# Reordering the start of an attention and feed-forward kernel: first weight block before the layer norm weights, activation table loaded at once, the fourth x tile loaded among the first blocks

**Profile.** How to read it: one execution, slowest core, us unless ns; L and a number is a source line. 1 busy time by engine, 2 the same in 40 slices (tenths; PEclk the granted TensorE clock), 3 DMA queues, 4 the chain that set the end, 5 groups by cost and what they waited for, 6 DMA issues and landing times.

```text
span 1704.4 us, 35146 instructions
## 1 busy us (share of the span) xinstructions
PE 1669.9 (98%) x12506; PEld 1487.4 (87%) x12506; DVE 845.7 (50%) x1650; ACT 669.0 (39%) x1276; POOL 385.1 (23%) x266
## 2 busy tenths in 40 slices
PE   6999999999999999999999999999999999999999
PEld 6999999998888888887788877788889999999998
DVE  5878888873333333335777777611112332333342
ACT  4676767663343333434555555412112121111110
POOL 0020404042112321133333333311212221111110
PEclk9999999999999999999999999999999999999999
DMA  8886767662223232234344333343435536333341
GB/s 245 264 290 211 242 214 243 212 194 99 105 98 111 99 118 95 107 111 137 117 132 146 111 111 119 110 156 125 168 132 135 145 104 125 95 110 113 91 123 51
DMA packets 176067, 243.46 MB, mean 143 GB/s; under 512 B 86492, under 2 KB 102876, under 8 KB 175460
## 3 DMA queue, kind: packets, MB, share of 16 engines
q1 hardware_dynamic: 175972, 242.15, 45.2%
HBM read 178.90 MB, written 63.20 MB: 142 GB/s over the span
## 4 chain that ended last, share of the span: by engine, by line
PE 94%; DMA 3%; ACT 1%; issue 1%; DVE 1%; SPq 0%; ACTq 0%; DVEq 0%
PE acc L806 56%; PE acc L665 14%; PE wps L806 7%; PE xps L922 2%; PE xps L644 2%; PE xps L791 2%; PE xps L905 2%; PE xps L780 2%; PE xps L736 2%; PE wps L711 2%; DMA x_in<-in_x 2%; PE wps L644 1%; DMA wc_raw<-in_L_cond_weight 1%; PE wps L654 1%; PE xps L727 1%
## 5 line engine op out<-in xcount | busy, mean ns | idle before, releaser
L806 PE MATMUL acc<-w_hi,act_hi 128*128 128x512 f32 (+1 forms) x1280 | 499.1, 390 | 3.5 <-DVE c_sum L1189 1.4
L806 PE MATMUL acc<-w_lo,act_hi 128*128 128x512 f32 (+1 forms) x1280 | 488.9, 382 | 0.0
L806 PE MATMUL acc<-w_hi,act_lo 128*128 128x512 f32 (+1 forms) x1280 | 488.6, 382 | 0.0
L1441 POOL TENSOR_TENSOR act_lo<-act_raw,act_hi 128x1024 fp32r<-128x1024 f32 x91 | 229.5, 2522 | 777.5 <-ACT act_hi L1007 777.5
L665 PE MATMUL acc<-wc,x_st 128*128 x2048 | 307.6, 297 | 1.4 <-DVE wc L1160 0.7
L806 PEld LDWEIGHTS acc<-w_hi,act_hi 128*128 128x128 f32 x1280 | 241.2, 188 | 51.1 <-issue 6.2
L806 PEld LDWEIGHTS acc<-w_hi,act_lo 128*128 128x128 f32 x1280 | 241.0, 188 | 45.7
L806 PEld LDWEIGHTS acc<-w_lo,act_hi 128*128 128x128 f32 x1280 | 241.4, 189 | 42.1
L665 PEld LDWEIGHTS acc<-wc,x_st 128*128 128x128 f32 x2048 | 268.1, 189 | 7.6 <-issue 3.5
L1275 DVE TENSOR_SCALAR nat<-acc 128x512 f32<-128x512 f32 x64 | 44.3, 692 | 246.7 <-PE acc L806 246.7
L1435 POOL TENSOR_TENSOR c_sum<-c_sum,c_part 128x256 f32<-128x256 f32 x64 | 69.3, 1083 | 309.0 <-DVE c_sum L1189 309.0
(11 more groups left out here) (152 smaller groups left out, 2426.7 us busy)
## 6 DMA issues: line engine op xcount, KB each, us to landing
wc_raw<-in_L_cond_weight SPq DMA_DIRECT2D x128, 256.0 KB, 4.2
x_tr<-xT_d SPq DMA_DIRECT2D x96, 256.0 KB, 3.4
act_raw<-cT_d SPq DMA_DIRECT2D x48, 512.0 KB, 3.9
gl_st<-g_d SPq DMA_DIRECT2D x64, 136.5 KB, 2.7
x_in<-in_x SPq DMA_DIRECT2D x32, 256.0 KB, 4.7
xT_d<-x_tr SPq DMA_DIRECT2D x32, 256.0 KB, 3.9
cT_d<-cT_sb SPq DMA_DIRECT2D x64, 128.0 KB, 3.6
w_raw<-in_L_attn_w_qkv SPq DMA_DIRECT2D x16, 512.0 KB
```

What stands on the lines that cost most here:

```text
L806: last = nc.tensor.matmul(dst, a[:, u, k, :], w[:, k, cols], start=(k == 0 and n == 0), stop=(close and k == KC - 1 and n == 2))
L1441: nc.gpsimd.tensor_tensor(act_lo[:, u, :, :], act_raw[:, u, :, :], act_hi[:, u, :, :].bitcast(F32), ALU.subtract).then_inc(act_lo_ready[u], 1)
```

**Timings so far.**

| | before |
|---|---|
| median of 3 runs | 1706.96 us (1701.97 to 1708.43) |
| profiled execution | 1706.21 us, span 1704.4 us |
| TensorE matmuls (PE) busy | 1669.9 us, 98% of the span |
| VectorE (DVE) busy | 845.7 us, 50% |
| ScalarE (ACT) busy | 669.0 us, 39% |
| GpSimd (POOL) busy | 385.1 us, 23% |
| chain that ended last | PE 94%, DMA 3%, ACT 1%, issue 1%, DVE 1% |

**Reference program.**

```python
c = einsum('bsi,boi->bso', x, L0_cond_weight[itok_B_3_7])
q, k, v = split(clip(c @ w_qkv.T, -8, 8), 3)
q, k = layer_norm(q) * q_ln_w + q_ln_b, layer_norm(k) * k_ln_w + k_ln_b
x = x + softmax(mask(q @ k.T * scale + alibi)) @ v @ w_out.T
y = x @ base_weight.T + base_bias + lora(x, itok_B_6_15)
x = x + y @ W.T + b + gated_lora(y)
```

**Change tried.** SyncE issues the four layer norm transfers in steps 48 to 51 (NT is 16) instead of ahead of the first weight block, and the load of x for step 3 after the issue of block 15 instead of after the stores of the first two turned x tiles. ScalarE runs a one-column copy as its first instruction and waits for the scaled layer norm weights after the last step; VectorE scales them there. TensorE waits for the packed ids and loads the four words into registers after turning block 8 and x tile 0 instead of before block 0.

```diff
--- before.py
+++ after.py
@@ -366,9 +366,11 @@
             start(sp, from_one_sp)
             sp.dma_start(ids_sb[0:1, 0:B], ids_expert.rearrange("(a n) -> a n", a=1)).then_inc(ids_in, 16)
             sp.dma_start(ids_sb[0:1, B:2 * B], ids_lora.rearrange("(a n) -> a n", a=1)).then_inc(ids_in, 16)
-            with nc.allow_non_contiguous_dma(reason="layer norm weights by column"):
-                for n, col in enumerate((q_w, q_b, k_w, k_b)):
-                    sp.dma_start(ln_cols[:, n, :], col.rearrange("(k p) -> p k", p=P)).then_inc(cols_in, 16)
+
+            def load_columns(n):
+
+                with nc.allow_non_contiguous_dma(reason="layer norm weights by column"):
+                    sp.dma_start(ln_cols[:, n, :], (q_w, q_b, k_w, k_b)[n].rearrange("(k p) -> p k", p=P)).then_inc(cols_in, 16)
 
             def load_block(g):
 
@@ -420,6 +422,8 @@
                     load_xT(i + 5)
                 for g in wc_blocks(i):
                     load_block(g + RAW_SLOTS)
+                if 0 <= i - 3 * NT < 4:
+                    load_columns(i - 3 * NT)
                 if i == STEPS - NT:
                     load_w(K, 0)
                 if i == STEPS - 8:
@@ -598,9 +602,10 @@
                     load_x(g // 2)
             for g in range(RAW_SLOTS, NT + RAW_SLOTS):
                 load_block(g)
+                if g == NT - 1:
+                    load_x(3)
             for i in range(2):
                 store_xT(i)
-            load_x(3)
             over_steps(step, nothing)
             for i in range(STEPS - 3, STEPS):
                 store_c(i)
@@ -621,8 +626,6 @@
         def _(pe):
             start(pe, from_one_pe)
             pe.wait_ge(ident_ready, 2)
-
-            pe.wait_ge(ids_in, 32)
 
             def turn_x(i):
 
@@ -688,12 +691,13 @@
 
             packed = None
             word = pe.alloc_register("word")
-            pe.wait_ge(ids_packed, PACK)
-            packs = [pe.value_load(ids_pack[0:1, n:n + 1], min_val=0, max_val=E ** PACK - 1) for n in range(B // PACK)]
             for g in range(NT):
                 turn_block(g)
                 if g in (NT // 2, NT // 2 + 2):
                     turn_x((g - NT // 2) // 2)
+                if g == NT // 2:
+                    pe.wait_ge(ids_packed, PACK)
+                    packs = [pe.value_load(ids_pack[0:1, n:n + 1], min_val=0, max_val=E ** PACK - 1) for n in range(B // PACK)]
             over_steps(step, turn_c)
             pe.wait_ge(wc_lo_ready, NT * (PASSES + 1))
             pe.wait_ge(c_summed, 2 * STEPS)
@@ -1126,7 +1130,7 @@
                                                     heads[s * S:(s + 1) * S, :, :, two, :], ACT.Copy)
                 last.then_inc(v_spread, 1)
 
-            act.wait_ge(cols_scaled, 1)
+            nc.scalar.activation(std_rstd[:, 0:1], eps_col[:, 0:1], ACT.Copy)
             for g in range(NT):
                 block_hi(g)
                 if g in (NT // 2, NT // 2 + 2):
@@ -1134,6 +1138,7 @@
             over_steps(step, copy_c)
             for i in range(STEPS - 2, STEPS):
                 copy_c(i)
+            act.wait_ge(cols_scaled, 1)
             over_phases(act, nothing, main, prep, tail, mid)
             over_combine(act, main_combine, tail)
             before_last()
@@ -1150,9 +1155,6 @@
             for k in range(1, PACK):
                 dve.wait_ge(ids_packed, k)
                 nc.vector.scalar_tensor_tensor(ids_pack[:, :], ids_pack[:, :], float(E), experts[:, :, PACK - 1 - k], ALU.mult, ALU.add).then_inc(ids_packed, 1)
-            dve.wait_ge(cols_in, 64)
-            nc.vector.tensor_scalar(ln_cols[:, 0:2, :], ln_cols[:, 0:2, :], SCALE, None, ALU.mult).then_inc(cols_scaled, 1)
-
             def block_lo(g):
 
                 dve.wait_ge(wc_hi_ready, g + 1)
@@ -1212,6 +1214,8 @@
                 if g in (NT // 2, NT // 2 + 2):
                     x_lo((g - NT // 2) // 2)
             over_steps(step, nothing)
+            dve.wait_ge(cols_in, 64)
+            nc.vector.tensor_scalar(ln_cols[:, 0:2, :], ln_cols[:, 0:2, :], SCALE, None, ALU.mult).then_inc(cols_scaled, 1)
             for w in range(2):
                 dve.wait_ge(c_ready[w], QUARTERS * PAIRS)
 
```

**Effect.** The edit hardly moved the run time (-0.28%).

The kernel after the change took 1702.24 us, median of 20 runs (1698.33 to 1705.48), against 1707.07 us for the kernel before on the same chip (20 runs, 1701.97 to 1712.24). The ratio is 0.9972, 95% interval 0.9963 to 0.9982, which is 3.1 to 6.3 us less. The profiled execution took 1700.1 us, with a span of 1698.3 us. TensorE's matmuls are busy for 1667.2 us (98%), VectorE for 844.9 us, ScalarE for 669.3 us and GpSimd for 382.3 us. These shares are those of before; the two traces differ most in the first 35 us. One execution in all that follows, 3262.32 us of the kernel with the word loads first again, lies far outside the others and is in no median or ratio.

A forecast was written before the change was run, and what follows sets the result against it. The prediction took TensorE to bound the kernel nearly throughout, but transfers to bind its first 27 us. Its terms, 2.8 + 0.8 - 0.3 = 3.3 us gained, gave 1703.6 us, range 1699 to 1707.5.

The forecast's parts named there:

- The first block goes out 2.8 us earlier, and the first product with it: At SyncE's start: without four layer norm transfers ahead, first weight block and first product both move forward about 2.8 us.
- The waves keep their length, the transfers bind: Before the first product: two later waves of weight blocks stay 6.41 and 5.23 us from issue to use, transfers filling queues.
- x of step 3 is worth 0.8 us: At 32.87 us the matmul queue idled 0.80 us for the fourth x tile; loaded earlier, it arrives in time, gaining 0.8 us.
- The table load counts for nothing: ScalarE's 1.28 us table load at 9.71 us goes away; TensorE waits there for transfers, so no gain was counted.
- The word loads cost 0.3 us in their new place: Expert word loads now interrupt turning at block 8; most should fall into the wait for the next wave, 0.3 us charged.
- The layer norm transfers land later at no cost: In steps 48 to 51, where the layer norm transfers land, nothing was expected to wait for them.
- What is won before the first product reaches the end, because no slack follows: Time won before the first product should reach the kernel's end, since TensorE, busy 98% of the span, follows without slack.

**Why the prediction was right, and where its terms were off.**

The prediction was 1703.6 us and the kernel took 1702.24 us, a gain of 4.8 us (3.1 to 6.3 us) where 3.3 us had been added up. That it came so close is partly luck: one term was put at a third of its size, and single executions of the kernel after lie between 1698.33 and 1705.48 us. With that term as measured the sum is 4.7 to 5.7 us.

**The main cause** is the order in which SyncE issues its transfers, in two places: the first weight block ahead of the layer norm weights, and x of step 3 among the first blocks. With these two edits alone the kernel took 0.9963 of the time of before (interval 0.9951 to 0.9975). With both undone, and the early table load and the moved word loads left in, it took 1.0002 of it (0.999 to 1.0014). The granted clock doesn't explain the gain: executions with the same mean clock of 0.996 took 1710.1 us before and 1704.9 us after, on one chip.

**The first block goes out 2.8 us earlier, and the first product with it: right.** The block went out at 1.82 instead of 4.66 us, and the first product started at 24.58 instead of 27.34 us, 2.76 us earlier. Over all ten traces of this study, the five with the layer norm transfers in front have their first product at 26.71 to 28.47 us, the five without at 24.58 to 25.93 us.

**The waves keep their length, the transfers bind: half right.** The wave that took 6.41 us took 6.67 us. Behind it, in the trace of the kernel after, TensorE waits for VectorE's half of the splitting (1.17 us before block 14, 1.14 us before the first product), so the last blocks are bound by splitting and not by transfers. This isn't the work of the change: a second profile of the kernel before has the same two waits (1.17 and 1.14 us), where the first one had a third wave of 5.23 us.

**x of step 3 is worth 0.8 us: this is the step that failed.** The direction was right and the size was a third of what it is. I read the price from the idle time of TensorE, 0.80 us in the trace of the kernel before. But the granted clock was 0.50 just before, from 25 to 30 us, which is 1.2 of TensorE's 2.4 GHz, and step 0 took 2.07 and 1.72 us for products that take 1.30 and 1.23 us at the full clock; the slow work had filled most of the wait. A second profile of the same kernel, with the clock full in that stretch, shows 2.03 us of idle time, and the kernel after with this load put back behind the stores shows 2.17 us. In the four traces with the late load, step 1 starts 5.61 to 6.52 us behind the first product, in the six with the early load 3.36 to 3.46 us. The term is 2.2 to 3.2 us.

The price could have been read from when the tile landed. The chain of waits has the transfer from issue to landing, in the first and in the second profile of the kernel before:

```profile
27.12 5.70 DMA x_in<-in_x
```

```profile
26.49 5.38 DMA x_in<-in_x
```

In the first it landed at 32.82 us. At the full clock a step's work from its first product to the next turn of an x tile takes 2.92 us (33.28 to 36.20 us in the same trace), so behind the first product at 27.34 us TensorE would have been there at 30.26 us: a wait of 2.6 us, an estimate from these rows. The load was so late because six blocks of the next half stood ahead of it in SyncE's order, each waiting for a buffer to come free, and then two stores. After the change it goes out at 18.29 us, and the six blocks follow from 18.76 to 23.36 us.

What the half clock itself cost the kernel before stays open. Both of its profiles turn the first finished sum at 86.0 us, but the one with the full clock in step 0 fell to the half clock later, between 33 and 37 us.

The Trainium skill, in "TensorE: Matmul & The Clock Gate" (Part 1, the clock gate), gives two states, 1.2 GHz for an idle engine and 2.4 GHz for a busy one. The rows of this case agree: 0.50 and 1.00 are these two levels.

**The table load counts for nothing: right for the order of before, wrong for the order after.** It took 1.28 us in every trace. With the blocks early and the word loads still in front, TensorE waits 1.14 us behind the load at the first split, and the first product comes 1.18 us later than with the early load (25.93 against 24.75 us). These are single traces, and two of the kernel before differ by 0.63 us. Whether it would also cost that with the word loads moved wasn't tried. The Trainium skill, in "ScalarE: Activation LUTs" (What ACT_TABLE_LOAD costs), gives about 1283 ns for the load alone, which agrees with the 1.28 us here.

**The word loads cost 0.3 us in their new place: not contradicted, and not measured alone.** The four take up to 2.97 us together, and TensorE stands for 1.31 us behind block 8. With the loads put back ahead of block 0 the first turn came at 7.17 instead of 4.79 us, yet the first product at 24.75 instead of 24.58 us. Either place costs about the same; what the loads cost against none wasn't tried.

**The layer norm transfers land later at no cost: right.** They go out between 164.5 and 173.1 us, and no wait of TensorE for data stands between 150 and 180 us.

**What is won before the first product reaches the end, because no slack follows: right in size, but there is slack.** The traces of before and after are 2.76 us apart at the first product, 5.34 us at step 1, 5.66 us at the first finished sum and 6.1 us at the end. But between 35 and 120 us TensorE waits again for later x tiles, in sum some 2.2 and 2.4 us in two traces of the kernel before and 1.4 and 3.9 us in two of the kernel after. These waits differ from execution to execution of one kernel and blur the marks behind step 1.

Two things stay open. One is how the gain in time divides between the two orders. With the layer norm transfers alone put back in front the kernel took 0.9974 of before, with the load of x of step 3 alone put back 0.9972, not to be told from the 0.9972 of the whole change; their marks at the first finished sum say 2.1 to 3.3 us each. But on the chip of these two runs the only run that keeps both orders, with the word loads back in front, took 0.9942 (0.9926 to 0.9958), and against that run either order is worth some 3.9 us, 1705.81 and 1705.71 against 1701.87 us. The other is why that run was the fastest of all by its ratio, from five executions: no row explains it.

**What to carry to other kernels.**

On a queue that issues in order, look at what stands in front of the first transfer and in front of any transfer that an early step waits for: 16 KB of weights that are first used at 373 us, and six blocks and two stores ahead of an x tile, cost some 5 us here. Price a wait by when the transfer lands and when the engine would be there at its full clock, and not by the idle time that one trace shows, since slow work can fill part of the wait. When a start is moved forward, ask again of each small cost that was hidden (a table load, register loads) whether it still is.

**What the runs showed of the hardware that was not expected.**

With the four register loads of TensorE in front of its first turn, 2.97 us pass between the end of packing at 4.20 us and that turn at 7.17 us, where the kernel after starts turning at 4.79 us: up to 0.74 us a load.

The granted clock differs from execution to execution of one kernel, and the times go with it. With x of step 3 late again, the three executions with a mean clock of 0.995 took 1708.36 to 1711.3 us, the one at 0.999 took 1700.13 us. A change of 5 us is of the size of that scatter, which is why the marks in the traces, and not single times, had to tell its parts apart.
